# Query product two groups ahead and maximum entries spread over the steps, in a transformer tower with attention

**Trace summary.** How to read it: one execution, slowest core, us unless ns; L and a number is a source line. 1 busy time by engine, 2 the same in 40 slices (tenths; PEclk the granted TensorE clock), 3 DMA queues, 4 the chain that set the end, 5 groups by cost and what they waited for, 6 DMA issues and landing times.

```text
span 2227.8 us, 23286 instructions
## 1 busy us (share of the span) xinstructions
PE 1734.2 (78%) x8217; PEld 785.3 (35%) x8217; DVE 1211.3 (54%) x1794; ACT 709.1 (32%) x808; POOL 456.4 (20%) x433
## 2 busy tenths in 40 slices
PE   2438888878888888879888888888888988527774
PEld 1224333333443333334443333334333433313332
DVE  3454555566446555665465556565555455317775
ACT  0012333334333333234333332343334434203332
POOL 1500111100001222300002224000040000047776
PEclk9658999988889999889899999899899999659997
DMA  6000000010000000100000000000000000012221
GB/s 232 20 19 1 0 1 1 1 39 1 1 19 7 6 8 8 51 1 1 19 3 5 6 5 11 0 1 13 10 19 1 1 1 1 26 46 68 71 79 23
DMA packets 31817, 45.83 MB, mean 21 GB/s; under 512 B 18492, under 2 KB 19985, under 8 KB 30184
## 3 DMA queue, kind: packets, MB, share of 16 engines
q1 hardware_dynamic: 17476, 25.07, 4.1%
q0 software_dynamic: 9216, 8.78, 1.4%
q10 hardware_dynamic: 5028, 10.66, 1.3%
HBM read 20.88 MB, written 28.61 MB: 22 GB/s over the span
## 4 chain that ended last, share of the span: by engine, by line
PE 56%; DVE 30%; issue 7%; POOL 4%; ACTq 1%; ACT 1%; DVEq 1%; DMA 0%; POOLq 0%; SPq 0%
DVE mx L1145 17%; PE ps_o L677 15%; PE ps_a L589 9%; PE ps_s L755 7%; PE ps_s L763 4%; PE ps_a L595 4%; PE ps_s L757 4%; PE ps_o L834 2%; PE ps_m L631 2%; POOL h L504 2%; PE ps_m L685 1%; PE ps_s L825 1%; PE ps_m L572 1%; PE ps_m L623 1%; POOL slots_x L488 1%
## 5 line engine op out<-in xcount | busy, mean ns | idle before, releaser
L1145 DVE TENSOR_REDUCE mx<-ps_a 128x2 f32<-128x1024 f32 x512 | 627.1, 1225 | 503.2 <-PE ps_a L589 496.6
L934 ACT ACTIVATE p<-ps_s 128x1024 f32<-128x1024 f32 x512 | 524.4, 1024 | 1022.7 <-PE ps_s L763 1021.0
L677 PE MATMUL ps_o<-p,xn 128*64 128x512 f32 x2048 | 600.2, 667 | 0.1
L589 PE MATMUL ps_a<-xT,q 64*128 64x512 f32 x1024 | 255.2, 486 | 203.0 <-DVE mx L1145 169.1
L488 POOL DMA_INDIRECT slots_x<-xw,put_at x128 | 130.9, 1023 | 1006.2 <-DVE put_at L1248 974.4
L755 PE MATMUL ps_s<-q,xT 64*128 64x512 f32 x1024 | 261.0, 500 | 0.0
L589 PEld LDWEIGHTS ps_a<-xT,q 64*128 64x128 f32 x1024 | 112.6, 200 | 366.7 <-DVE mx L1145 270.3
L504 POOL TENSOR_TENSOR h<-h,tmp 128x504 f32<-128x504 f32 (+1 forms) x80 | 101.1, 1263 | 582.0 <-DVE tmp L1138 579.7
L763 PE MATMUL ps_s<-q,xT 64*128 64x512 f32 x1024 | 220.0, 419 | 0.0
L757 PE MATMUL ps_s<-q,xT 64*128 64x512 f32 x1024 | 217.0, 414 | 0.0
L755 PEld LDWEIGHTS ps_s<-q,xT 64*128 64x128 f32 x1024 | 103.5, 194 | 220.1 <-issue 117.5
(11 more groups left out here) (174 smaller groups left out, 1239.9 us busy)
## 6 DMA issues: line engine op xcount, KB each, us to landing
slots_x<-h ACTq DMA_DIRECT2D x16, 650.0 KB, 9.7
xhl<-slots_x SPq DMA_DIRECT2D x40, 260.0 KB, 2.7
xh<-in_x SPq DMA_DIRECT2D x8, 528.0 KB, 7.7
xc<-in_x SPq DMA_DIRECT2D x8, 512.0 KB, 9.3
out<-h SPq DMA_DIRECT2D x4, 1024.0 KB, 3.9
out<-p,add_at POOLq DMA_INDIRECT x160, 2.2
slots_x<-xw,put_at POOLq DMA_INDIRECT x128, 2.2
xn<-in_L_ffn_w SPq DMA_DIRECT2D x24, 64.0 KB
```

Of the source, the lines that this page charges most:

```text
L589: pe.matmul(ps_a[:, (p + half) % 2, :], q1[rows, t % 2, qt * P:(qt + 1) * P], xT[rows, x, 0, c * 512:(c + 1) * 512], start=True, stop=True ...
L677: mm = pe.matmul(ps_o[D * i:D * (i + 1), :], xn[:, t // G % 2, 2 * j + i, :], p32[:, j % R32, i * 512:(i + 1) * 512], start=(j == 0), stop ...
L934: act.activation(p32[:, j % R32, :], ps_s[:, 2 * (j % 2):2 * (j % 2) + 2, :], ACT.Exp, scale=SCALE).then_inc(p_ready, 1)
L1145: dve.tensor_reduce(mx[:, a % QT, 2 * (a // QT):2 * (a // QT) + 2], ps_a[:], AX.X, ALU.max).then_inc(a_used, 2)
```

**Old kernel.**

| what | before |
| --- | --- |
| median of 3 runs (lowest to highest) | 2230.73 us (2227.2 to 2232.35) |
| the profiled execution: its time, its span | 2229.53 us, 2227.8 us |
| TensorE (PE) busy | 1734.2 us, 78% |
| VectorE (DVE) busy | 1211.3 us, 54% |
| ScalarE (ACT) busy | 709.1 us, 32% |
| GpSimd (POOL) busy | 456.4 us, 20% |
| mean granted TensorE clock | 0.884 |

**Computes.**

```python
y = relu(batchnorm(einsum('oc,bchw->bohw', conv1_w, x) + conv1_b))
wdyn = einsum('ok,bkhw->bohw', conv2_w, y) + conv2_b       # nine tap weights per pixel
h = einsum('bckhw,bkhw->bchw', unfold(x), wdyn)            # the nine taps
n = layernorm(h)
q, k, v = n @ Wq.T + bq, n @ Wk.T + bk, n @ Wv.T + bv
scores = einsum('bid,bjd->bij', q, k) / 8                  # 4096 x 4096 for each image
prob = softmax(where(mask, scores, -1e9), -1)
h = h + einsum('bij,bjd->bid', where(mask, prob, 0), v) @ Wo.T + bo
# then layernorm, top-1 routing to 8 experts with a capacity, two layers of weights, weighted and added to h
```

**Patch.** The query product of a group is made two groups ahead, not one, so that a group's maximum entries can begin in the first step of the group before; `q1` gets a third buffer and `qlo` a second. At the start a second query product is made, and none in the last two groups. The entries are laid out anew: "A" begins in step 0 or 1 in place of 2 or 3, fewer steps hold two of them, the taps begin in step 2 in place of 4. The bank list follows: in the taps groups the convolution product comes in step 0 and the query product behind it in step 1; in the group called root the query product stands between the first two transposes. Banks and their number stay as they were: two pairs for the scores and two banks for the ring; `RB`, `SB` and `ONE` (2, 2 and 1) only name them.

```diff
-    PLAIN = ["", "", "A", "AA", "A", "A", "A", "A", "AA", "A", "A", "AA", "A", "A", "A", "", ""]
+    PLAIN = ["A", "A", "A", "A", "A", "A", "A", "A", "AA", "A", "A", "A", "A", "A", "A", "", ""]
     RING = {
         "plain": PLAIN, "last": [""] * 17,
-        "norm": ["", "", "", "A", "A", "AA", "A", "AA", "A", "AA", "", "AA", "A", "A", "AA", "", ""],
-        "root": ["", "", "A", "A", "AA", "A", "A", "AA", "AA", "", "AA", "", "A", "A", "AA", "", ""],
-        "taps": ["", "", "A", "A", "At", "At", "At", "A", "AtA", "At", "AtA", "At", "AtA", "At", "A", "", ""],
-        "keys": PLAIN,
-        "logits": ["", "", "Al", "Al", "Al", "AA", "Al", "AAl", "Al", "AA", "AA", "Al", "AAl", "", "", "", "c"],
+        "norm": ["A", "A", "", "A", "AA", "A", "AA", "A", "A", "AA", "", "A", "AA", "", "A", "", ""],
+        "root": ["A", "A", "A", "AA", "A", "A", "A", "", "AA", "", "AA", "", "AA", "A", "A", "", ""],
+        "taps": ["A", "A", "At", "At", "At", "At", "At", "A", "At", "At", "At", "At", "AA", "A", "A", "", ""],
+        "keys": ["", "A", "A", "AA", "A", "A", "A", "A", "", "AA", "A", "", "AA", "AA", "A", "", ""],
+        "logits": ["A", "A", "Al", "Al", "Al", "A", "AlA", "Al", "AlA", "A", "AA", "Al", "Al", "", "", "", "c"],
     }
...
     BANK = {
         "plain": {0: "q", 5: "post"},
         "last": {5: "post"},
-        "taps": {0: "q", 1: "conv", 6: "post"},
-        "root": {0: "q", 5: "post", 12: "T0", 13: "T1", 14: "T2", 15: "T3"},
-        "keys": {0: "q", 1: "T4", 2: "T5", 3: "T6", 4: "T7", 6: "post", 9: "mask"},
+        "taps": {0: "conv", 1: "q", 6: "post"},
+        "root": {5: "post", 12: "T0", 13: "q", 14: "T1", 15: "T2"},
+        "keys": {0: "q", 1: "T3", 2: "T4", 3: "T5", 4: "T6", 5: "T7", 6: "post", 9: "mask"},
...
-        q1 = sb("q1", [P, 2, GQ], F32R)
+        q1 = sb("q1", [P, 3, GQ], F32R)
         q2 = sb("q2", [P, 2, GQ], F32R)
-        qlo = sb("qlo", [P, GQ])
+        qlo = sb("qlo", [P, 2, GQ])
...
+                    if c == 1:
+                        u_product(1)
+                        pe.wait_ge(q_ready, 2)
...
                 if what == "q":
-                    return q_ready, t + 2
+                    return q_ready, t + 3
...
                 elif what == "q":
-                    u_product(t + 1)
+                    u_product(t + 2)
```

More of the change, by code:

```diff
@@ L113, in tower @@
     BANK["norm"] = BANK["plain"]
+    RB = 2
+    SB = 2
+    ONE = RB // 2
     R32 = 4
@@ L131, in tower @@
         out_rows = out.rearrange("b s d -> (b s) d")
-        ps_s = psum("ps_s", [P, 4, 512])
-        ps_a = psum("ps_a", [P, 2, 512])
+        ps_sa = psum("ps_sa", [P, 6, 512])
+        ps_s = ps_sa[:, 0:2 * SB, :]
+        ps_a = ps_sa[:, 2 * SB:2 * SB + RB, :]
         ps_o = psum("ps_o", [P, 512])
@@ L310, in places_of @@
         def places_of(entries_so_far):
-            return len(entries_so_far) + entries_so_far.count("A")
+            return ONE * len(entries_so_far) + (2 - ONE) * entries_so_far.count("A")
         TAP_ENTRIES = PCH * TAPS
-        START = TAP_ENTRIES + QT * KC
+        START = ONE * TAP_ENTRIES + QT * KC
         count = {kind: places_of("".join(RING[kind])) for kind in RING}
         assert count["plain"] == count["norm"] == count["root"] == count["keys"] == QT * KC
-        assert count["taps"] == QT * KC + TAPS and count["logits"] == QT * KC + KC + 1
+        assert count["taps"] == QT * KC + ONE * TAPS and count["logits"] == QT * KC + ONE * (KC + 1)
         def stream(start, group, finish):
@@ L348, in split_entries, with bank_at, a_bank, a_pair @@
             return here[:cut], here[cut:]
-        def bank_at(kind, j, first, more):
+        def bank_at(kind, j, t, more):
             what = BANK[kind].get(j)
-            if what == "post" and first or what and what[0] == "T" and not more:
+            if what == "post" and t == 0 or what and what[0] == "T" and not more or what == "q" and t + 2 >= B * G:
                 return None
             return what
+        def a_bank(at):
+            return ps_a[:, at % RB, :]
+        def a_pair(at):
+            n = at % RB
+            return ps_a[:, n:n + 2, :] if n + 1 < RB else ps_a[:, 0:RB:RB - 1, :]
         products = (tmp[:, 0, :, :], tmp[:, 1, :, :], y32[:].rearrange("p (r w) -> p r w", w=WW))
@@ L508, in start @@
                     for kk in range(1, TAPS):
-                        add_tap(0, i, 0, i * TAPS + kk, kk)
+                        add_tap(0, i, 0, ONE * (i * TAPS + kk), kk)
                 pool.wait_ge(zero_out, 16 * FILLS)
@@ L573, in u_product, with ring_free @@
                 mm.then_inc(q_full, 1)
-            def ring_free(base, p):
-                if p >= 2:
-                    pe.wait_ge(a_used, base + p - 1)
+            def ring_free(at):
+                if at >= RB:
+                    pe.wait_ge(a_used, at - RB + 1)
             HALVES = (slice(0, D), slice(D, P))
@@ L586, in a_products @@
                 for half in range(2):
-                    ring_free(base, p + half)
+                    ring_free(base + p + half)
                 for half, rows in enumerate(HALVES):
-                    pe.matmul(ps_a[:, (p + half) % 2, :], q1[rows, t % 2, qt * P:(qt + 1) * P],
+                    pe.matmul(a_bank(base + p + half), q1[rows, t % 3, qt * P:(qt + 1) * P],
                               xT[rows, x, 0, c * 512:(c + 1) * 512], start=True, stop=True).then_inc(a_full, 1)
             def tap_product(base, p, par, k):
-                ring_free(base, p)
+                ring_free(base + p)
                 for part in range(2):
-                    mm = pe.matmul(ps_a[:, p % 2, :], tapw[:, part, CENTER_FIRST[k], :, :], y[:, par, :],
+                    mm = pe.matmul(a_bank(base + p), tapw[:, part, CENTER_FIRST[k], :, :], y[:, par, :],
                                    start=(part == 0), stop=(part == 1))
-                mm.then_inc(a_full, 1)
+                mm.then_inc(a_full, ONE)
             def logits_product(base, p, im, c):
-                ring_free(base, p)
+                ring_free(base + p)
                 pe.wait_ge(x2_ready, KC * im + c + 1)
@@ L604, in logits_product @@
                         at = (2 * v + m) * P
-                        mm = pe.matmul(ps_a[:, p % 2, m * 4 * E:(m + 1) * 4 * E], y[:, c % 2, at:at + P], gw_p[:],
+                        mm = pe.matmul(a_bank(base + p)[:, m * 4 * E:(m + 1) * 4 * E], y[:, c % 2, at:at + P], gw_p[:],
                                        start=(v == 0), stop=(v == 1))
-                mm.then_inc(a_full, 1)
+                mm.then_inc(a_full, ONE)
             def count_product(base, p, im):
-                ring_free(base, p)
+                ring_free(base + p)
                 pe.wait_ge(cp_ready, im + 1)
-                pe.matmul(ps_a[:, p % 2, 0:E], before[:], cum[:, 1, N - 1, :], start=True, stop=False)
-                pe.matmul(ps_a[:, p % 2, 0:E], ones[:], carry[:], start=False, stop=True).then_inc(a_full, 1)
+                pe.matmul(a_bank(base + p)[:, 0:E], before[:], cum[:, 1, N - 1, :], start=True, stop=False)
+                pe.matmul(a_bank(base + p)[:, 0:E], ones[:], carry[:], start=False, stop=True).then_inc(a_full, ONE)
             def conv_product(im, i):
@@ L650, in start @@
                     for k in range(TAPS):
-                        tap_product(0, i * TAPS + k, i % 2, k)
+                        tap_product(0, ONE * (i * TAPS + k), i % 2, k)
                 pe.wait_ge(xn_ready, 1)
@@ L664, in start @@
                             a = c // 2 * QT + i
-                            a_products(0, TAP_ENTRIES + 2 * a, 0, a)
+                            a_products(0, ONE * TAP_ENTRIES + 2 * a, 0, a)
                 pe.wait_ge(mask_ready, 1)
@@ L746, in group @@
                 x = im % 2
-                first = t == 0
                 last_bank = None
@@ L750, in group @@
                     step = t * STEPS + j
-                    if step >= 2:
-                        pe.wait_ge(p_ready, step - 1)
+                    if step >= SB:
+                        pe.wait_ge(p_ready, step - SB + 1)
                     keys = slice(j * P, (j + 1) * P)
                     for half, rows in enumerate(HALVES):
-                        pe.matmul(ps_s[:, 2 * (j % 2) + half, :], xT[rows, x, 0, keys], q1[rows, t % 2, :], start=True, stop=False)
+                        pe.matmul(ps_s[:, 2 * (j % SB) + half, :], xT[rows, x, 0, keys], q1[rows, t % 3, :], start=True, stop=False)
                     for half, rows in enumerate(HALVES):
-                        pe.matmul(ps_s[:, 2 * (j % 2) + half, :], xT[rows, x, 1, keys], q1[rows, t % 2, :], start=False, stop=False)
+                        pe.matmul(ps_s[:, 2 * (j % SB) + half, :], xT[rows, x, 1, keys], q1[rows, t % 3, :], start=False, stop=False)
                     if j == 0:
@@ L762, in group @@
                     for half, rows in enumerate(HALVES):
```

(49 more changed lines are left out.)

20 lines of the change are left out of this document (10 added, 10 removed).

**Predicted.** TensorE, one stream in program order, was taken to bound the attention stage; 77 us from doubled steps and 25 to 35 from the clock, against 12 and 3 us of costs, made about -90 us: 2140 us, range 2085 to 2190.

**Outcome.** Change in run time: -3.7%.

| | before | after |
| --- | --- | --- |
| median (lowest to highest) | 2228.97 us (2226.78 to 2232.35) | 2146.17 us (2144.49 to 2148.64) |
| ratio, 95% interval | | 0.9628 (0.961 to 0.9646) |
| profiled span | 2227.8 us | 2142.7 us |
| PE busy / span minus PE busy | 1734.2 / 493.6 us | 1672.8 / 469.9 us |
| mean granted TensorE clock | 0.884 | 0.913 |

What follows compares the result with a forecast made beforehand.

Steps and rivals of the forecast that it cites:

- The bound, TensorE in program order in front of two banks: Attention stage: TensorE works 43 to 47 us of a group's 52, VectorE 28 to 29; TensorE waits at two maximum banks.
- Doubled steps: Steps with two maximum entries fall from 115 to 70; each avoided one saves an estimated 1.7 us, 77 us together.
- The granted clock: Fewer gaps mean fewer slow-clock stretches: a third to half of 3.6 us back in some 20 groups, 25 to 35 us.
- The query product waiting for VectorE's split of the convolution product: In 12 taps groups the query product waits in the shared bank for VectorE's split: 1 us each, 12 us lost.
- the forecast's rival: Attention groups: moved waits reappear elsewhere, the bank chain adds 2 us to each of 12 groups: 2250 us; chance slower 0.06.
- The second query product at the start: At the kernel's start, one more query product costs 3 us.

**Why the prediction was right, and where its terms were not.**

The forecast was 2140 us in a range of 2085 to 2190; the kernel took 2146.17 us against 2228.97 (ratio 0.9628). Direction and size held. That the sum came so close was partly luck: the doubled steps were priced about 37 us too high and a new wait 12 us too low, while the clock brought about 30 us more than forecast, and these errors largely cancelled.

**The bound, TensorE in program order in front of two banks: right.** TensorE, standing in front of the two maximum banks, set the time of the attention groups. VectorE's busy time hardly changed (1211.3 to 1208.3 us) and the kernel still gained 83 us, so it was the order and not the amount of VectorE's work that cost.

**Doubled steps (two maximum entries in one step), forecast 1.7 us for each of 45, 77 us: right in kind, too large, and not one price.** Where the clock was full in every variant, in the plain groups of the last image, putting two doubles back into each group cost 2.56 us, 1.28 each: 0.51 us before the second entry and 0.78 before the next step's. Putting all 45 back, with single entries moved as little as possible, took the kernel from 2146 to 2186 us: 40 us, 0.9 each. With the old last eight steps put back in the taps groups alone, 24 doubles more, each beside a tap and with another tap and maximum entry in the step behind, the kernel took 2213 us: 67 us, 2.8 for each double, though two taps also came later there. Being beside a tap is not enough for that price: in the run with all 45 put back, 24 doubles stood beside a tap too, but the step behind held no maximum entry, and the taps groups took 22.9 us longer, 0.95 for each. A double beside a tap with a full step behind it cost about three times as much. The 1.7 had been read from such a costly one and multiplied with all 45.

**The granted clock, forecast 25 to 35 us: right in kind, half of its size.** TensorE's busy time for the same instructions fell by 61 us (some 11 of them came with the doubles, and are in their 40 us as well), the mean granted clock rose from 0.884 to 0.913, and in the attention groups the length times (1 - clock) fell from 138 to 66 us. That the place of the waits matters, and not the number of doubles or the sum of idle time, is shown by one run: with the single double of each taps group moved from step 12 to step 8, beside a tap, idle time in these groups was 87.0 us against 89.4, but they took 17.7 us longer, their loss to the clock rose from 10.4 to 40.8 us, and the kernel took 2171 us against 2146. In one of its groups waits of 1.22 and 0.87 us, 1.6 us apart, are followed by products at half speed (1.2 in place of 2.4 GHz; 1.98 us for four where 1.08 is usual). In the changed kernel a single wait of 1.55 us at the same place left the clock at 1.00. The Trainium skill, "TensorE: Matmul & The Clock Gate", section "A second HAM failure mode: psum-queue depth-cycling", tells of a kernel in which short idle moments between groups of matmuls, as it cycled through PSUM banks, made the clock swing between its two states. This trace agrees: no wait close ahead of that fall was longer than 1.22 us.

But the same waits do not bring the clock down each time. Behind the doubled step it fell in 7 of the 12 groups of that run, and in another of its groups waits of 1.22, 0.87 and 0.79 us left it at 1.00; in the kernel before it fell there in all 12, in the changed kernel in none. Behind the query product's wait of 1.99 us, which is the same in both, it fell in 6 of 12 groups of the changed kernel and in 11 with the double moved. What decides between groups with the same waits is not shown.

**The query product waiting for VectorE's split of the convolution product (its read-out from the shared bank), forecast 1 us in each of 12 groups: right in place, half of the wait and a third of its cost.** The wait is 1.99 us, 23.8 us in all, and it costs more than itself. With the query product one step later, and nothing else changed, the kernel took 2111 us: 35 us less. The taps groups were 35.1 us shorter, 25.2 of them idle time and 9.9 busy time, as the clock stayed at 1.00 in all 12. This term left out who stands ahead on VectorE; only the forecast's rival counted that, with 2 us for each of the 12 groups, which is what the trace shows. The changed lists put maximum entries into steps 0 and 1, so the reduction of 1.22 us, and 0.93 us in which VectorE waits for that entry, come before the split (0.82 and 0.69 us). With the old lists and the same bank order that wait was only 7.6 us. The Trainium skill says, in "TensorE: Matmul & The Clock Gate", section "Architectural detail: the array is 16× 32×32, not 1× 128×128", that VectorE's queue is strictly first in, first out; the timeline agrees, as in a taps group the split starts at 284.00 us, right behind the reduction, though the convolution product had ended at 281.5. With the query product first and the convolution product second, the wait only moved: 23.8 us at the first tap, 12.0 us at the convolution, 2152 us in all.

**The second query product at the start, forecast 3 us: right**, 2.65 us.

**The rival, that moved waits reappear elsewhere and the kernel ends at 2250 us: true in part.** The waits ahead of the tap products did not shrink (53.6 to 59.7 us), the query wait is new, and in the groups with the next image's layernorm a wait of 3.17 us ahead of a maximum product became (in the first of them) one of 6.23 us, as the entries came before VectorE had finished. In these three groups idle time rose by 2 us, and all of their 11.6 us of gain is busy time. It was far from enough to undo the rest.

**The main cause.** The lists of entries made the kernel faster, not the early query product as such: with the old lists and everything else of the change kept, the kernel took 2226 us (ratio 0.9986, 0.9966 to 1.0006). The query product two groups ahead only lets the entries begin in step 0 or 1, so that in the taps and plain groups 16 of them fit with one doubled step in place of three. About 40 of the 83 us are the 45 doubles that went, mostly plain waiting (32 us more idle time in the attention groups when they were put back). The rest is TensorE working at the higher clock: with all 115 doubles, but in lists that begin early and spread them differently, the attention groups were still 46 us shorter than before at 6 us more idle time. That the spread of the waits does this was shown for the taps groups alone, by the run that moved one double and the one that moved the query product; which entries of the other groups matter was not tried and stays open.

**What to carry to other kernels.**

When TensorE shares two banks with a slower reader, keep the entries one per step where they fit, and where two must share a step, keep the step behind it light: here a double cost 0.9 to 1.3 us in that case and up to 2.8 us with a full step behind. When a product moves earlier, follow the reader's own order: whatever is placed ahead of the read-out of a shared bank becomes a wait for the next user of that bank, and giving that user one step more can bring more than the wait itself (35 us here, for waits of 24). Compare granted clock and busy time as well as idle time, since short waits can be paid for twice.

**What the runs showed of the hardware that was not expected.**

Two schedules with the same number of doubled steps and nearly the same idle time in the taps groups (87.0 and 89.4 us) differed by 17.7 us in these groups and by 25 us in all, because the granted clock in them was 0.91 to 0.97 in one and 0.97 to 1.00 in the other. No wait close ahead of the falls in the taps groups was longer than 2 us: they came behind a single one of 1.99 us, or behind those of a doubled step (1.22, 0.87 and up to 0.79 us). Nor did the same waits always bring the clock down: behind the 1.99 us it fell in 6 of the 12 groups of the changed kernel, and two groups alike to 0.02 us in their starts up to there differed in it. Removing that wait from the 12 groups brought 35 us, not 24, with the clock of all 12 at 1.00.

Such differences reach groups that nobody touched. The root group of the last image took 46.8 us in the changed kernel and 49.7 us with one double of the taps groups moved, with the same lists and the same idle time (8.5 and 8.4 us), at a clock of 0.96 and 0.90. A few microseconds between two variants can therefore come from the clock in groups that the edit did not touch.
